# Turning the attention probabilities: two row tiles of 64 queries and columns, or four of 32

**Trace summary.** One profiled execution on the slowest core, in us unless ns is written; L12 is line 12 of the kernel. 1 busy time (PEld: TensorE's weight loads), 2 busy tenths in 40 slices (PEclk: granted clock), 3 DMA queues, 4 the chain that ended last, 5 costly groups with the idle time before them and its releaser, 6 DMA issues.

```text
span 2017.0 us, 51858 instructions
## 1 busy us (share of the span) xinstructions
PE 1895.5 (94%) x22199; PEld 1517.3 (75%) x22210; DVE 1051.1 (52%) x2497; ACT 770.8 (38%) x1249; POOL 61.7 (3%) x94
## 2 busy tenths in 40 slices
PE   7999999999999999999999999999999979986888
PEld 5688888888888888888888888888888855554444
DVE  5354545454545454545454545454545445266776
ACT  3143434343434343434343434343434322344233
POOL 0000000000000000000000000000000014022000
PEclk9999999999999999999999999999999979988999
DMA  5020202020202020202020102010201032620000
GB/s 186 1 67 2 67 2 67 2 67 2 67 2 67 2 67 2 67 2 67 2 67 5 64 4 65 8 61 4 65 11 58 2 142 105 155 98 1 1 16 27
DMA packets 58025, 89.05 MB, mean 44 GB/s; under 512 B 19024, under 2 KB 35408, under 8 KB 56400
## 3 DMA queue, kind: packets, MB, share of 16 engines
q1 hardware_dynamic: 57808, 85.59, 13.4%
HBM read 81.39 MB, written 4.19 MB: 42 GB/s over the span
## 4 chain that ended last, share of the span: by engine, by line
PE 87%; DVE 7%; issue 4%; ACT 1%; DMA 1%; POOL 0%; SPq 0%; DVEq 0%; ACTq 0%; POOLq 0%
PE PS L301 21%; PE PS L302 18%; PE PS L303 18%; PE PS L693 6%; PE PS L368 6%; PE PS L384 5%; PE PS L349 5%; PE PS L723 2%; DVE prob L517 1%; PE PS L813 1%; PE PS L1358 1%; DVE c_lo L445 1%; PE PS L362 1%; DMA x_n<-in_x 1%; DVE o_sb L1029 1%
## 5 line engine op out<-in xcount | busy, mean ns | idle before, releaser
L301 PE MATMUL PS<-wv_hi,c_hi 128*128 128x256 f32 (+1 forms) x1664 | 480.3, 289 | 0.0
L303 PE MATMUL PS<-wv_hi,c_lo 128*128 128x256 f32 (+1 forms) x1664 | 468.4, 281 | 0.0
L302 PE MATMUL PS<-wv_lo,c_hi 128*128 128x256 f32 (+1 forms) x1664 | 466.5, 280 | 0.0
L301 PE MATMUL PS<-c_hi,wk_hi 128*128 128x512 f32 (+2 forms) x1024 | 375.8, 367 | 12.3 <-DVE c_lo L445 12.3
L302 PE MATMUL PS<-c_lo,wk_hi 128*128 128x512 f32 (+2 forms) x1024 | 359.7, 351 | 0.0
L303 PE MATMUL PS<-c_hi,wk_lo 128*128 128x512 f32 (+2 forms) x1024 | 355.3, 347 | 0.0
L301 PEld LDWEIGHTS PS<-wv_hi,c_hi 128*128 128x128 f32 (+1 forms) x1664 | 306.0, 184 | 43.2 <-issue 19.5
L303 PEld LDWEIGHTS PS<-wv_hi,c_lo 128*128 128x128 f32 (+1 forms) x1664 | 307.8, 185 | 0.0
L302 PEld LDWEIGHTS PS<-wv_lo,c_hi 128*128 128x128 f32 (+1 forms) x1664 | 307.6, 185 | 0.1
L301 PEld LDWEIGHTS PS<-c_hi,wk_hi 128*128 128x128 f32 x1024 | 195.2, 191 | 78.1 <-issue 42.2
L423 ACT ACTIVATE kT<-PS,bk_col 128x512 f32<-128x512 f32 (+1 forms) x128 | 83.0, 649 | 405.8 <-PE PS L303 405.6
(11 more groups left out here) (161 smaller groups left out, 1922.2 us busy)
## 6 DMA issues: line engine op xcount, KB each, us to landing
c_raw<-in_ctx SPq DMA_DIRECT2D x32, 1024.0 KB, 5.3
c_raw<-in_ctx SPq DMA_DIRECT2D x16, 644.0 KB, 4.3
c_raw<-in_ctx SPq DMA_DIRECT2D x16, 512.0 KB, 3.9
raw<-in_w_gate SPq DMA_DIRECT2D x1, 4096.0 KB, 13.3
raw<-in_w_up SPq DMA_DIRECT2D x1, 4096.0 KB, 17.3
raw<-in_w_down SPq DMA_DIRECT2D x1, 4096.0 KB, 12.5
x_n<-in_x SPq DMA_DIRECT2D x1, 2048.0 KB, 13.1
x_res<-in_x SPq DMA_DIRECT2D x1, 2048.0 KB, 9.1
```

The source lines that it names most:

```text
L301: pe.matmul(psum, lh, rh, start=(i == 0), stop=False)
L302: pe.matmul(psum, lh, rl, start=False, stop=False)
L303: last = pe.matmul(psum, ll, rh, start=False, stop=(i == n - 1))
```

**Old kernel.**

| what | value |
|---|---|
| time, median of 3 runs (lowest to highest) | 2018.6 us (2017.31 to 2019.47) |
| the profiled execution, its time and its span | 2018.99 us, 2017.0 us |
| TensorE matmuls busy | 1895.5 us, 94% of the span |
| TensorE weight loads busy (overlapping) | 1517.3 us, 75% |
| VectorE busy | 1051.1 us, 52% |
| ScalarE busy | 770.8 us, 38% |
| granted TensorE clock over the span, as a share of full speed | 0.975 |

**Reference program.**

```python
query = split_heads(q @ w_q.T + b_q)          # q: (16, 64, 512)
key   = split_heads(k @ w_k.T + b_k)          # k, v: (16, 1601, 512)
value = split_heads(v @ w_v.T + b_v)
scores = jnp.einsum('bhqd,bhkd->bhqk', query, key) / np.sqrt(D_K)
scores = jnp.where(mask == 0, -1e9, scores)
attn = jax.nn.softmax(scores, axis=-1)
x = jnp.einsum('bhqk,bhkd->bhqd', attn, value)
```

**Change tried.** The rows of a `prob` tile are turned in four blocks of 32 (half of a head's queries) instead of two of 64. A transpose then has 32 rows and 32 columns of the identity, 48 of them stand in place of 24, and block q writes bank q of PSUM, 12 chunks x 32 columns. The two parts of a turn (chunks 0 to 7, then 8 to 11) are gone. The last chunk of 65 keys, still turned as a whole, goes to the end of bank 0. ScalarE copies banks 0 and 2, VectorE banks 1 and 3; each copy interleaves its half of the queries into `probT`, whose layout stays.

```diff
-PARTS = (range(0, 8), range(8, WHOLE))
+QS = S // 2
...
-                pe.transpose(PS[0:m, 2, 2 * P:3 * P], prob[i][:, WHOLE * P:WHOLE * P + m], ident[:, :])
-                for part in range(2):
-                    for c in PARTS[part]:
-                        for h in range(HG):
-                            rows = slice(S * h, S * h + S)
-                            at = (c - PARTS[part][0]) * S
-                            mm = pe.transpose(PS[:, 2 * part + h, at:at + S], prob[i][rows, c * P:(c + 1) * P],
-                                              ident[rows, rows])
-                            if c == PARTS[part][-1]:
-                                mm.then_inc(turned, 1)
+                pe.transpose(PS[0:m, 0, WHOLE * QS:BANK], prob[i][:, WHOLE * P:WHOLE * P + m], ident[:, :])
+                for c in range(WHOLE):
+                    for q in range(4):
+                        rows = slice(QS * q, QS * q + QS)
+                        mm = pe.transpose(PS[:, q, c * QS:(c + 1) * QS], prob[i][rows, c * P:(c + 1) * P],
+                                          ident[rows, rows])
+                        if c == WHOLE - 1:
+                            mm.then_inc(turned, 1)
...
-            h = 0 if eng_name == "act" else 1
-            for part in range(2):
-                cs = PARTS[part]
-                eng.wait_ge(turned, per_batch(b, 32, 16 * s + 4 * i + 2 * part + h + 1))
-                if (part, h) == (1, 0):
+            for q in (0, 2) if eng_name == "act" else (1, 3):
+                eng.wait_ge(turned, per_batch(b, 32, 16 * s + 4 * i + q + 1))
+                if q == 0:
                     m = chunk_rows(WHOLE)
-                    copy(eng_name, eng, probT[i][0:m, WHOLE * P:CH * P], PS[0:m, 2, 2 * P:3 * P])
-                at = (WHOLE * h + cs[0]) * S
-                copy(eng_name, eng, probT[i][:, at:at + len(cs) * S],
-                     PS[:, 2 * part + h, 0:len(cs) * S]).then_inc(laid[eng_name], 1)
+                    copy(eng_name, eng, probT[i][0:m, WHOLE * P:CH * P], PS[0:m, 0, WHOLE * QS:BANK])
+                h, half = divmod(q, 2)
+                dst = probT[i][:, WHOLE * S * h:WHOLE * S * (h + 1)].rearrange("p (c r n) -> p c r n", r=2, n=QS)
+                copy(eng_name, eng, dst[:, :, half, :], PS[:, q, 0:WHOLE * QS].rearrange(
+                    "p (c n) -> p c n", n=QS)).then_inc(laid[eng_name], 1)
```

**Estimate beforehand.** TensorE was taken to bound the kernel; over 128 turns, 0 to 12 us less if the load sets the rhythm (likelier), 40 us if streaming does. Forecast 2008 us, range 1974 to 2035; how these were weighted is not given.

**Outcome.** New time over old: 1.0178, so slower.

The changed kernel takes 2051.16 us (median of 4 runs, 2050.49 to 2058.62), beside 2017.95 us of the kernel before: a ratio of 1.0178, 95% interval 1.0161 to 1.0196. The change costs 33 us. The profiled execution took 2050.61 us, with a span of 2048.8 us, 31.8 us more than before.

A forecast was written before the change was run, and what follows sets the result against it.

The forecast's parts named there:

- the turn would hardly get shorter: Turns on TensorE: with the load as likelier limit, 48 pairs take 0.67 to 0.77 us, 0 to 12 us less in all.
- the load of 128 columns: Transposes of a turn: the weight load keeps a tile near 56 to 64 ns, 14 to 16 ns a pair; judged likelier.
- the streaming: Transposes of a turn: if moving columns set the rhythm, 9 ns a pair, 0.31 us less a turn, 40 us in all.
- some 50 ns of loading: Transposes' weight loads: 139 ns, against 110 for 32 columns and 185 for the full array, leave this, as much as streaming.
- the copies would cost nothing: Copies after a turn: same elements, later start, about 2.8 us of fill to finish in, engines with slack; no effect expected.
- The forecast way to a slower end: Turns: loads of 32-row tiles don't overlap fully, 24 ns a pair, 0.38 us more a turn, kernel at about 2067 us.
- the 128 turns count with what they occupy on TensorE: Whole kernel: TensorE bounds it where the change acts, the chain of waits being 87% TensorE, so turns count by TensorE time.

**Why the prediction was wrong.**

**That the turn would hardly get shorter** was right; the reason given for it is not shown. A turn transposes the probabilities of two heads, now in four row tiles of 32 queries in place of two of 64. The prediction took the load of 128 columns, not the streaming of the identity's columns, for the limit of a row tile, with 14 to 16 ns a pair of load and matmul. Measured are 15.3 ns a pair and 0.87 us a turn in place of 0.89, 2.6 us for all 128 turns. With the transposes of two of the four tiles left out, a turn still lasted 0.86 us: the time belongs to each tile, 61 to 64 ns a transpose, whether 32 or 64 columns move. That rules out the streaming and a floor for each pair. It doesn't single out the load's columns: weigh, the burst of 208 pairs that multiplies the turned probabilities with the values, loads 32 columns at a time, and its pairs take 4 x 14.7 = 59 ns in each of their four tiles all the same. The prediction's "some 50 ns of loading" is not what its rows give for columns either: 139 - 110 = 29 ns for 96 more columns would be some 39 ns for 128.

The Trainium skill (TensorE: Matmul & The Clock Gate, Part 2: What happens when you issue a matmul) says that a load's timing goes by its columns and not by its rows. The transposes' loads agree, 139 ns with 64 rows and 138 ns with 32. The loads of the fills (the projections of keys and values between the turns), also of 128 columns but with 128 rows, take 188 ns, as the trace of the kernel before has it (min/median/max ns):

```profile
L303 PEld LDWEIGHTS PS<-c_hi,wk_lo x1024: 187/188/334, 12.8 to 1634.9; 128*128 128x128 f32 x171
```

So the rule does not hold for all loads of this kernel; the fills' operands are also of another float type (float32r), and no run separates the two.

**That the copies would cost nothing** was right: ScalarE's copies of probabilities took 131.8 us (130.8 before), VectorE's 130.4 (130.3), and TensorE's transposes waited 5.3 us for VectorE's copies (4.8).

**The forecast way to a slower end**, loads of 32-row tiles that don't overlap, at 24 ns a pair, did not occur.

**The step that failed is the sum**: "the 128 turns count with what they occupy on TensorE". It priced the transposes by their time on the array and took everything else in TensorE's program as it was. (Its sums take the old turn once at 0.74 us and elsewhere at 24 x 32 ns = 0.77 us; over 128 turns that is 4 us and decides nothing.) But 24 more transposes a turn are 48 more instructions, 192 in a phase (half a batch). The instructions are loaded in packets of 16 KB, 256 at a time, and the added ones move the places where these blocks end. In the kernel before, the ends in weigh fell after pair 134 or 130, where TensorE idled for 0.05 us at most. In the changed kernel one falls after pair 166 or 194 of the 208 pairs of weigh, in each of the 30 phases of the loop.

**The main cause of the 33 us is this placement of the instruction blocks**: TensorE stands still 30 times, 35.0 us in all, in weigh, which the change doesn't touch; no tile and no semaphore holds it there, and its next instructions are still being loaded. Two runs show it from both sides. The kernel before, with 152 unused instructions put where TensorE is idle anyway, lost 37.8 us with 31 such stalls (2055.72 us); the changed kernel with 100 of them took 2015.58 us, a ratio to the kernel before of 0.9997 (0.9985 to 1.0008). With 48 of them in the changed kernel the stalls were halved (17.9 us). Why a late place in weigh costs so much is an inference: a fill goes on for 0.12 to 0.23 us a matmul, long enough for a load that starts under it, while weigh uses up a pair of instructions in 14.7 ns (3.05 us for 208), so that a block of 256 instructions lasts 1.9 us there, less than the 2.3 to 2.6 us from the start of a load to the first matmul of the new block.

So the change by itself is worth about nothing: moving fewer columns does not shorten a transpose's time in its tile, and what the change cost came by way of the program's length.

**What to carry to other kernels.**

Where an engine runs through hundreds of short instructions, a change in their number anywhere ahead in its program may cost or give more than the work itself. When idle time with no releaser stands at the same instruction in every round of a loop, count the instructions between such places and compare with the packets of the instruction queue; then move the block ends by some unused instructions in idle time before judging the change. Look at the next block end too: with 152 unused instructions in the changed kernel the stalls left weigh and came back ten matmuls behind it, 15 of them with 36.1 us in all, and the kernel took 2058.16 us.

**What the hardware showed that was not expected.**

From the start of a 16 KB instruction load to the first matmul of the new block pass 2.3 to 2.6 us in the stalls shown: 0.9 to 1.3 us for the packet and 1.2 to 1.4 us more (in the changed kernel a load from 1048.95 to 1049.92 and the matmul at 1051.29; in the kernel before with 152 unused instructions loads from 1003.82 to 1004.98 and from 1055.11 to 1056.29, matmuls at 1006.18 and 1057.73).

How late in weigh a block ends decides the price. Over all phases of the loop, TensorE idled for 0.05 us at most at an end at pair 130 or 134, 0.2 us at pair 142, up to 0.55 us at pair 144, and 0.8 to 1.8 us at pairs 166 to 194. When the sequencer asks for a load was not measured.

Once the price was twice that: with a block end ten matmuls behind weigh, at the end of the transfer of a 1024 KB tile, the stall was 2.4 us on average. Whether the load stood behind the tile's packets was not taken apart.
